# A two-layer tower on one core: earlier score tiles, spread Newton steps and swapped last blocks in the latent loop, and the experts' loop written out

### What does this kernel compute?

```python
def experts(x):                    # n = 2048 tokens, 8 experts, hidden width 256
    probs = softmax(xf @ Wr.T + br)
    top2_prob, top2_idx = top_k(probs, 2)
    comb = zeros((n, e)).at[arange(n)[:, None], top2_idx].add(top2_prob)
    h = gelu(einsum('nd,edh->enh', xf, W1) + b1[:, None, :])
    o = einsum('enh,ehd->end', h, W2) + b2[:, None, :]
    return einsum('ne,end->nd', comb, o)

def latent(x):                     # 8 groups x 16 heads, L = 100 latent rows, FF = 128
    ...                            # kc, vc: latent keys and values, 100 rows per group
    qk = einsum('bsghd,blgd->bghsl', q, kc) * (1.0 / DQK ** 0.5)
    att = softmax(qk, axis=-1)
    z = einsum('bghsl,blgd->bsghd', att, vc).reshape(b, s, G * H * DV)
    zn = _l2norm(z, G * H * DV) * wz_g1
    h1 = silu(zn @ wz_w1 + wz_b1)
    h1n = _l2norm(h1, 2 * FF) * wz_g2
    return silu(h1n @ wz_w2 + wz_b2)
```

### What does the change do?

In the latent phase score tiles are made 8, 7, 5 and 4 steps ahead (6, 6, 5 and 4 behind a block of three heads), and the shares and value products of the next group move to other steps. A Newton step of the inverse root takes three instructions instead of four; in the first batch its four steps stand five loop steps apart, both halves share one root of the norm, and the closing stages stand further apart. At the end the block order becomes (last five, half 0), (last three, half 0), (last five, half 1), (last three, half 1), and half 0's closing stages start four steps sooner. In the experts phase logits are made beside the transposes, the loop is unrolled, hidden products start without the routing weights, and the transposes and biases are placed inside the first pass; the low parts of W1 are made in four pieces.

```diff
         NC = B * S // BANK
+        TURNS, BIASES = {3: (0, 1), 4: (2, 3)}, {5: (0, 1), 6: (2, 3)}
...
         @block.gpsimd
         def _(e):
-            e.wait_ge(weights_in, 16 * 7)
-            nc.gpsimd.tensor_copy(w1_parts[:, 0], w1[:]).then_inc(w1_high, 1)
-            e.wait_ge(w1_high, START + 1)
-            nc.gpsimd.tensor_tensor(w1_parts[:, 1], w1[:], w1_parts[:, 0].bitcast(F32), ALU.subtract).then_inc(w1_ready, 1)
+            e.wait_ge(w1_in, 16)
+            e.wait_ge(norm.scaled, START + 4)
+            for i in range(4):
+                mine = slice(2 * i, 2 * i + 2)
+                nc.gpsimd.tensor_copy(w1_parts[:, 0, mine], w1[:, mine]).then_inc(w1_high, 1)
+                e.wait_ge(w1_high, START + i + 1)
+                nc.gpsimd.tensor_tensor(w1_parts[:, 1, mine], w1[:, mine], w1_parts[:, 0, mine].bitcast(F32), ALU.subtract).then_inc(w1_ready, 1)
...
+            def logits(g):
+                e.wait_ge(norm.xT_ready, START + g + 1)
+                for t in range(4 * g, 4 * g + 4):
+                    mm = e.matmul(ps_out[:, 0, 0, t * E:(t + 1) * E], xT[:, t * P:(t + 1) * P], wr[:], start=True, stop=True)
+                mm.then_inc(logits_ready, 1)
+
+            for g in range(NT // 4):
+                norm.turn(e, g)
+                if g == 1:
+                    e.wait_ge(router_in, 32)
+                if g >= 1:
+                    logits(g - 1)
+            logits(NT // 4 - 1)
...
+            def turn_weights(c):
+                if c == 0:
+                    e.wait_ge(comb_ready, START + 1)
                 if c >= 2:
                     e.wait_ge(combT_ready, START + c - 1)
                 for j in range(4):
                     mm = e.transpose(ps_t[0:E, c % 2, j * P:(j + 1) * P], comb[:, 4 * c + j, :], ident[:])
                 mm.then_inc(combT_turned, 1)
-            for c in range(NC):
-                e.wait_ge(combT_ready, START + c + 1)
+
+            def make_bias(c):
+                e.wait_ge(combT_ready, START + NC)
                 if c >= 2:
                     e.wait_ge(bias_added, START + c - 1)
                 for j in range(4):
                     t = 4 * c + j
-                    mm = e.matmul(ps_out[:, c % 2, j, :], combT[:, t * P:(t + 1) * P], b2[:], start=True, stop=True)
+                    mm = e.matmul(ps_t[:, c % 2, j * P:(j + 1) * P], combT[:, t * P:(t + 1) * P], b2[:], start=True, stop=True)
                 mm.then_inc(bias_ready, 1)
-            e.wait_ge(w1_ready, START + 1)
-            e.wait_ge(norm.xr_ready, START + NT // 4)
-            with e.Fori(0, NC) as c:
-                def out(x):
-                    e.wait_ge(hid_gelu, START + c * E + (x + 1))
-                    if x == 0:
-                        e.wait_ge(bias_added, START + NC)
-                    e.wait_ge(out_added, START + c * E + max(0, x - 1))
-                    for j in range(4):
-                        for k in range(2):
-                            mm = e.matmul(ps_out[:, x % 2, j, :], hid[:, x % 2, k, j * P:(j + 1) * P], w2[:, x, k, :],
-                                          start=(k == 0), stop=(k == 1))
-                    mm.then_inc(out_ready, 1)
-                for x in range(E):
-                    e.wait_ge(hid_gelu, START + c * E + max(0, x - 1))
...
+            def hidden(c, x):
+                n = c * E + x
+                if c == 0 and x % 2 == 0:
+                    e.wait_ge(w1_ready, START + x // 2 + 1)
+                if x == 0:
+                    e.wait_ge(norm.xr_ready, START + c + 1)
+                if n >= 2:
+                    e.wait_ge(hid_gelu, START + n - 1)
+                for k in range(2):
+                    for j, (w_part, x_part) in enumerate(PARTS):
+                        mm = e.matmul(ps_hid[:, x % 2, k, :], w1_parts[:, w_part, x, k * P:(k + 1) * P],
+                                      xr[:, x_part, c * BANK:(c + 1) * BANK], start=(j == 0), stop=(j == 2))
+                mm.then_inc(hid_ready, 1)
+
+            def out(c, x):
+                n = c * E + x
+                if n == 0:
+                    e.wait_ge(w2_in, 48)
+                    e.wait_ge(exp_asked, START + 1)
+                e.wait_ge(hid_gelu, START + n + 1)
+                if n >= 2:
+                    e.wait_ge(out_added, START + n - 1)
+                for j in range(4):
                     for k in range(2):
+                        mm = e.matmul(ps_out[:, x % 2, j, :], hid[:, x % 2, k, j * P:(j + 1) * P], w2[:, x, k, :],
+                                      start=(k == 0), stop=(k == 1))
+                mm.then_inc(out_ready, 1)
+
+            for n in range(NC * E + 1):
+                c, x = n // E, n % E
+                if n < NC * E:
+                    hidden(c, x)
+                if c == 0:
+                    for q in TURNS.get(x, ()):
+                        turn_weights(q)
+                    for q in BIASES.get(x, ()):
+                        make_bias(q)
+                if n >= 1:
+                    out((n - 1) // E, (n - 1) % E)
...
                         act = e.activation(hid[:, x % 2, k, :], ps_hid[:, x % 2, k, :], ACT.Gelu, bias=b1[:, x, k:k + 1])
                     act.then_inc(hid_gelu, 1)
+                    if c == 0:
+                        for q in TURNS.get(x, ()):
+                            e.wait_ge(combT_turned, START + q + 1)
+                            e.copy(combT[:, q * BANK:(q + 1) * BANK], ps_t[0:E, q % 2, :]).then_inc(combT_ready, 1)
...
+            def add_bias(q):
                 e.wait_ge(bias_ready, START + q + 1)
                 hv = h[:, 4 * q:4 * q + 4, :]
+                e.tensor_tensor(hv, ps_t[:, q % 2].rearrange("p (j d) -> p j d", j=4), hv, ALU.add).then_inc(bias_added, 1)
+                e.wait_ge(bias_added, START + q + 1)
+
+            for n in range(NC * E):
+                q, x = n // E, n % E
+                e.wait_ge(out_ready, START + n + 1)
+                e.wait_ge(out_added, START + n)
+                for j in range(4):
+                    t = 4 * q + j
+                    add = e.scalar_tensor_tensor(h[:, t, :], ps_out[:, x % 2, j, :], comb[:, t, x:x + 1], h[:, t, :], ALU.mult, ALU.add)
+                add.then_inc(out_added, 1)
+                if q == 0 and BIASES.get(x + 2):
+                    e.wait_ge(out_added, START + n + 1)
+                    for i in BIASES[x + 2]:
+                        add_bias(i)
...
-            LEAD = 7
+            LEAD = 8
...
-            steps = [(q, c, j) for q in range(FIVES) for c in range(2) for j in range(heads_of(q))]
+            blocks = [(q, c) for q in range(FIVES - 2) for c in range(2)] + [(q, c) for c in range(2) for q in (FIVES - 2, FIVES - 1)]
+            steps = [(q, c, j) for q, c in blocks for j in range(heads_of(q))]
             first_step = lambda q, c: steps.index((q, c, 0))
             begins = [first_step(q, 0) for q in range(FIVES)] + [K]
             adds = lambda n: sum(1 for q, c, j in steps[:n] if j < QH - 1)
-            KT = FIVES * TB
-            tile_of = lambda k: (k // TB, k % TB // 4, k % 4)
+            KT = 4 * len(blocks)
+            tile_of = lambda k: blocks[k // 4] + (k % 4,)
+            heads_in = lambda k: heads_of(tile_of(k)[0])
+            first_tile = lambda q, c: 4 * blocks.index((q, c))
             scored_at = []
             for k in range(KT):
                 q, c, i = tile_of(k)
-                behind = q > 0 and not full(q - 1 if c == 0 else q)
-                scored_at.append(first_step(q, c) - ((5, 5, 4, 3) if behind else (7, 5, 4, 3))[i])
+                behind = k >= 4 and heads_in(k - 4) < QH
+                scored_at.append(first_step(q, c) - ((6, 6, 5, 4) if behind else (8, 7, 5, 4))[i])
             scored = lambda n: [k for k in range(KT) if scored_at[k] == n]
             last_scored = lambda n: max(k for k in range(KT) if scored_at[k] <= n)
             finished = lambda n: [k - 1 for k in scored(n) if k > 0] + [KT - 1] * (n == scored_at[KT - 1] + 1)
-            wk_at = {begins[q - 1] - 1: q for q in range(1, FIVES)}
-            share_at = {(begins[q - 1] + heads_of(q - 1) - 1 if q else 2 - LEAD) + i: (q, i) for q in range(FIVES) for i in range(len(pieces(q)))}
-            wq_at = {(begins[q - 1] - 6 if q > 1 else 1 - LEAD): q for q in range(1, FIVES)}
-            vc_at = {begins[q - 1] + 1: q for q in range(1, FIVES)}
+            wk_at = {min(begins[q - 1], scored_at[first_tile(q, 0)]) - 1: q for q in range(1, FIVES)}
+            share_at = {}
+            for q in range(FIVES):
+                for i in range(len(pieces(q))):
+                    share_at[2 - LEAD + i if q == 0 else begins[q - 1] + ((1, 3) if q == FIVES - 1 else (3, 4, 8) if full(q - 1) else (1, 2, 4))[i]] = (q, i)
+            wq_at = {(begins[q - 1] - 7 if q > 1 else 1 - LEAD): q for q in range(1, FIVES)}
+            vc_at = {begins[q - 1] + (1 if full(q - 1) and q < FIVES - 1 else -1): q for q in range(1, FIVES)}
```

(126 more changed lines are left out.)

56 lines of the change are left out of this document (27 added, 29 removed).

### What does the profiler show before the change?

The page is one execution under the profiler, slowest core; times in us unless marked ns, Lnnn a source line. Parts: engine busy times, 40 slices in busy tenths (PEclk is TensorE's granted clock), DMA queues, the critical chain, the costliest instruction groups (busy, mean ns, idle before and its releaser), DMA issues.

```text
span 3178.9 us, 44887 instructions
## 1 busy us (share of the span) xinstructions
PE 2815.7 (89%) x14652; PEld 2271.3 (71%) x14652; DVE 2355.0 (74%) x4075; ACT 1759.1 (55%) x3401; POOL 2095.8 (66%) x1514
## 2 busy tenths in 40 slices
PE   1569989596999999779999999999988999999997
PEld 1446666485888888567777777778777777777775
DVE  1468988535666666668888888888888888888885
ACT  0268988244556565425555555555554555555553
POOL 5479978002777777427777777777666677777773
PEclk9879999698999999879999999999999999999998
DMA  1011100000000000101010100101000001110100
GB/s 45 23 37 24 26 20 14 27 0 27 1 1 1 1 1 1 49 31 43 31 45 31 46 31 33 43 31 43 31 31 31 31 33 44 37 46 31 46 18 7
DMA packets 44685, 86.91 MB, mean 27 GB/s; under 512 B 10676, under 2 KB 24780, under 8 KB 43824
## 3 DMA queue, kind: packets, MB, share of 16 engines
q1 hardware_dynamic: 42928, 81.00, 7.9%
q0 software_dynamic: 1536, 3.15, 0.4%
HBM read 64.44 MB, written 1.05 MB: 21 GB/s over the span
## 4 chain that ended last, share of the span: by engine, by line
PE 39%; issue 8%; POOL 6%; ACT 2%; DVE 2%; POOLq 0%; ACTq 0%; DVEq 0%
PE lat_ps_h L2077 14%; PE lat_ps_z L2088 8%; PE lat_ps_s L2027 8%; PE lat_ps_t L2056 6%; POOL lat_zz L1702 4%; PE lat_ps_s L2043 2%; PE lat_ps_s L2034 1%; POOL latm_att L1689 1%; ACT lat_zsq L1934 1%; POOL latm_wq L1665 0%; ACT latm_att L1917 0%; ACT latm_sc L1908 0%; POOL latm_vcg L1679 0%; DVE latm_top L1738 0%; DVE latm_sc L1743 0%
## 5 line engine op out<-in xcount | busy, mean ns | idle before, releaser
L1689 POOL TENSOR_TENSOR latm_att<-latm_sc,latm_tot 128x500 f32<-128x500 f32 (+1 forms) x416 | 421.5, 1013 | 486.2 <-DVE latm_tot L1752 485.7
L2077 PE MATMUL lat_ps_h<-latm_attT,latm_share 125*128 125x512 f32 (+1 forms) x2472 | 670.8, 406 | 10.5 <-DVE latm_attT L1758 10.3
L1702 POOL TENSOR_TENSOR lat_zz<-lat_zz,lat_zsq 128x512 f32<-128x512 f32 x508 | 656.3, 1292 | 19.4 <-ACT lat_zsq L1934 4.9
L1927 ACT CAST latm_attT<-lat_ps_t 125x512 fp32r<-125x512 f32 (+1 forms) x512 | 300.4, 587 | 649.9 <-PE lat_ps_t L2056 649.9
L2077 PEld LDWEIGHTS lat_ps_h<-latm_attT,latm_share 125*128 125x128 f32 (+1 forms) x2472 | 466.9, 190 | 121.3 <-DVE latm_attT L1758 13.8
L2088 PE MATMUL lat_ps_z<-latm_attT,lat_vc 100*128 100x512 f32 x1536 | 484.3, 424 | 0.0
L948 POOL TENSOR_SCALAR mha_probs<-mha_probs,mha_inv 128x1024 f32<-128x1024 f32 x128 | 364.5, 2849 | 121.9 <-DVE mha_inv L1169 121.8
L1758 DVE TENSOR_TENSOR latm_attT<-lat_ps_t,latm_attT 125x512 fp32r<-125x512 f32 (+1 forms) x512 | 351.2, 686 | 124.7 <-ACT latm_attT L1927 123.5
L2027 PE MATMUL lat_ps_s<-latm_wk,lat_xr 128*128 128x500 f32 (+1 forms) x1248 | 363.9, 401 | 13.9 <-DVE latm_share L1777 11.1
L2056 PEld LDWEIGHTS lat_ps_t<-ident,latm_att 128*125 128x125 f32 (+1 forms) x2048 | 283.5, 174 | 115.1 <-POOL latm_att L1689 52.8
L2056 PE MATMUL lat_ps_t<-ident,latm_att 128*125 128x128 f32 (+1 forms) x2048 | 317.3, 277 | 42.9 <-ACT latm_att L1917 18.8
(11 more groups left out here) (357 smaller groups left out, 4885.8 us busy)
## 6 DMA issues: line engine op xcount, KB each, us to landing
lat_w_in<-in_w_fives SPq DMA_DIRECT2D x52, 640.0 KB, 4.2
lat_wq_in<-in_wq_fives SPq DMA_DIRECT2D x52, 320.0 KB, 3.0
latm_share<-latm_share SPq DMA_DIRECT2D x200, 50.0 KB
ret_qk_head<-ret_qk_parts SPq DMA_DIRECT2D x256, 32.0 KB, 2.0
moe_w<-in_W SPq DMA_DIRECT2D x2, 1024.0 KB
ret_shared<-in_xpos_q SPq DMA_DIRECT2D x1, 1024.0 KB, 5.3
ret_shared<-in_xpos_k SPq DMA_DIRECT2D x1, 1024.0 KB, 4.7
latw_wkv<-in_Wkv SPq DMA_DIRECT2D x1, 1024.0 KB
```

The lines of the kernel that those rows point to most:

```text
L1689: nc.gpsimd.tensor_tensor(att[:, k % SLOTS].rearrange("p (j l) -> p j l", j=QH)[:, 0:n, 0:L], sc[:, u, 0:n * L].rearrange("p (j l) -> p j ...
L1702: nc.gpsimd.tensor_tensor(dst, dst, zsq[:, n % 2], ALU.add).then_inc(s["zz_added"], 1)
L1927: e.copy(attT[0:w, n % 2, 0], ps_t[0:w, :]).then_inc(s["attT_high"], 1)
L2077: mm = e.matmul(ps_h[:, f, c, :], share[0:w, q % 2, w_part, cols], attT[0:w, n % 2, a_part], start=(n % NS in (0, QH) and (a_part, w_part) ...
```

### How fast was the old version?

| what | value |
|---|---|
| median of 3 runs | 3175.82 us (3175.66 to 3178.82) |
| profiled execution, its own time | 3180.95 us |
| profiled execution, span in the trace | 3178.9 us |
| mean granted TensorE clock over the span | 0.954 |
| PE busy | 2815.7 us (89%) |
| DVE busy | 2355.0 us (74%) |
| POOL busy | 2095.8 us (66%) |
| ACT busy | 1759.1 us (55%) |

### What was expected?

TensorE was taken to bound the latent phase, so only its standstills could be won: 24 + 10 + 8 + 12 = 54 us, giving 3122 us. Range 3092 to 3152 us; faster by over 0.2% had a chance of 0.90.

### What happened to the run time?

Run time went down by 1.6%.

| | before | after |
|---|---|---|
| median | 3176.68 us (4 runs, 3175.66 to 3178.82) | 3128.36 us (4 runs, 3125.94 to 3130.13) |
| ratio to before | | 0.9842, 95% interval 0.983 to 0.9855 |
| profiled execution, span | 3178.9 us | 3124.1 us |

What follows compares the result with a forecast made beforehand.

Steps and rivals of the forecast that it cites:

- The passage: Passage from first to second batch: spreading closing work over more steps and shortening Newton chains wins 24 of about 30 us.
- The steady steps: Latent steady steps: scoring the last tile one step earlier removes about half of PE's 18.8 us copy waits, 10 us.
- The end: Last latent steps: half 0's closing chain no longer precedes half 1's sum of squares; with shorter Newton chains, 8 us.
- The experts: Experts phase: routing-weight wait of 7.4 us partly filled, pass-boundary waits of 5.2 us go, transposes and biases overlap; 12 us.
- POOL waiting for an attention slot: Latent blocks: tiles eight steps ahead with eight slots delay squares, 0.7 us in each of 104 blocks, 73 us; time 3195.

### Why the time came out near the forecast, and where its terms did not

The forecast was 3122 us and the time is 3128.36 us, but two of its four terms were far too small and two failed. By the profiled executions the two small ones gave 18.7 us more than forecast (9.2 and 9.5), the two failed ones 18.8 us less (7.8 and 11.0). That these cancel, and that the sum of 54 us came close to the 48.3 us of the medians, is luck.

The main cause: in the passage from the first batch to the second, the steps 240 to 480 went from 844.1 to 810.9 us in the profiled executions, -33.2 of -54.8. With the new closing work alone in the kernel before, the whole kernel went from 3181.28 to 3155.23 us and the passage to 820.0; with only the closing work put back to its old places in the changed kernel it took 3153.81 us, and the passage 26.5 us more. So most of the 33 is the closing work. The windows of the passage before and after (us; busy us of PE, PEld, DVE, ACT and POOL with their instructions; granted clock, DMA share, GB/s):

```profile
2198.80:3042.90 844.10, 798.40 (x3987) 644.49 (x3986) 701.62 (x1251) 467.45 (x970) 591.03 (x518) 0.98 0.10 35
2174.20:2985.20 811.00, 789.20 (x3990) 635.89 (x3988) 664.28 (x1227) 464.61 (x972) 585.89 (x518) 1.00 0.11 37
```

PE stood still for 45.7 us of it before (844.1 less 798.4) and for 21.8 us after. The other 9.2 us are busy time: the same work took less, with the mean granted clock up from 0.98 to 1.00.

**The passage, forecast 24 us: the mechanism was right, the size too small.** The forecast counted 148 missing matmuls in three stretches of 50 us, 30 us, and took 24 of them. Against the pace of the first 240 steps (786.6 us) the whole passage had lost 844.1 - 786.6 = 57.5 us, so the 30 us it counted were half of the loss; after, it still loses 26.5 us (810.9 - 784.4). The closing work alone gave 24.1 us; 9.1 more came with the earlier score tiles and the weights and shares that moved with them, which the forecast had not put here. It also gave the gain to the wrong cause in part: "spreads the same work over more steps". The small instructions of the Newton steps (128x4 or 128x8 elements) are not the same length at every place. On VectorE those of the first batch took 36.3 us before and 7.6 us after. Before, 35 of the 60 were held beside a working POOL and ended within 0.03 us of POOL's instruction; after, 6 of 36 were. With them at the same distance but moved to steps in which POOL works, all 36 were held: they took 28.9 us, the passage 10.7 us more, and the kernel 3140.81 us. The other part of the 26.5 us that the old places cost, some 16 (26.5 less 10.7), then goes with the Newton steps being five loop steps apart, the stages further apart and one norm root instead of two. That split is an estimate, and these three were not tried apart. The fused step (three instructions instead of four) is worth little: at the old places, 48 instructions instead of 60 took 35.0 us instead of 36.3.

**The steady steps, forecast 10 us: failed, 2.2 us in the first 240 steps.** The forecast took scoring a block's last tile one step earlier to halve PE's waits for ACT's copy of the last head. Those waits did go, but others took their turn. The waits of PE over 700 us of steady steps before:

```profile
PE lat_ps_t L2056 <- ACT latm_att L1917: 8.9, 21, 0.4
PE lat_ps_t L2056 <- issue: 4.4, 22, 0.2
```

and after:

```profile
PE lat_ps_s L2088 <- DVE latm_share L1833: 6.1, 21, 0.3
PE lat_ps_s L2088 <- DVE latm_wk L1827: 5.0, 22, 0.2
```

13.3 us became 11.1. One loop step of five makes no score tile and passes its PSUM bank through ACT and VectorE for the next weights; before, PE stood still there at the transposes, now it stands still one matmul group later, at the score tile that needs that bank.

**The end, forecast 8 us: failed, the end became longer.** The forecast had the first half's closing chain leave the last steps, and the wait of 4.4 us for the second half's sum of squares go. That wait went, but PE then waited 7.1 us at once for the second half's gate, where it had waited 2.8 before, and the chain moved into the last steps. From step 480 to the end it took 136.0 us before and 139.0 after (134.7 to 136.3 in three profiles with the old ending, 137.0 to 139.0 in four with the new one). The stretch behind the last step became shorter (38.0 to 32.3), the steps longer (98.0 to 106.7). Of these 8.7 us a wait of 3.9 us and the lower clock behind it (0.83 in the 10 us around it) are not the closing work's: the swap asks for the last group's query weights three steps after they are begun. Begun three steps earlier, steps 480 to 511 took 102.0 us and the end 133.7. With the old order of blocks and all else as changed, the kernel took 3126.11 us and the end 133.6. So without that wait the swap neither costs nor wins more than the 2 us by which two profiles of the changed kernel differ.

**The experts, forecast 12 us: right mechanism, too small; 21.5 us in the profiles and 19.9 with the experts changed alone.** The forecast's 12 us are about the sum of PE's waits, 7.4 and 5.2. It left out the logits, and named the overlap of transposes and biases without a price. All of it was work that PE did in front of the passes at a low clock (0.58 over the 22.3 us below). The timeline of PE before, from the logits to the first hidden products:

```profile
599.31 6.97 PE L762 MATMUL moe_ps_out<-moe_wr,xT 128*128 128x8 f32 x32 [1.38 <-ACT xT L198]
613.65 3.57 PE L769 MATMUL moe_ps_t<-ident,moe_comb 128*8 128x128 f32 x16 [7.37 <-DVE moe_comb L847]
617.16 4.48 PE L777 MATMUL moe_ps_out<-moe_b,moe_combT 8*128 8x128 f32 x32
621.57 4.37 PE L796 MATMUL moe_ps_hid<-moe_xr,moe_w_parts 128*128 x12
```

and after:

```profile
592.61 3.42 PE L771 MATMUL moe_ps_out<-moe_wr,xT 128*128 128x8 f32 x16
595.88 4.56 PE L810 MATMUL moe_ps_hid<-moe_xr,moe_w_parts 128*128 128x512 f32 x12
601.58 2.02 PE L824 MATMUL moe_ps_out<-moe_w,moe_hid 128*128 128x128 f32 x16 [1.14 <-ACT moe_hid L853]
...
608.03 1.03 PE L788 MATMUL moe_ps_t<-ident,moe_comb 128*8 128x128 f32 x8
```

Before, 22.3 us pass from the first logits (599.31) to the first hidden products (621.57): 7.0 of logits, 7.4 of waiting, 3.6 of transposes, 4.5 of biases. After, the hidden products follow on the logits at 595.88, which saves 15.3 us. The logits, made beside the transposes of the tokens, end 80.3 us behind the start of the last instruction of the phase in front instead of 87.0, which saves 6.7. From the first hidden product to the last expert matmul it takes 111.4 us against 110.0 before: PE is busy 5.5 us longer there with the transposes and biases (110.2 against 104.7), but stands still 4.1 us less (1.2 against 5.3). They are also shorter there: eight transposes take 1.03 us, where sixteen took 3.57.

**What might have made it slower did not come.** The forecast named POOL waiting for an attention slot, which was to delay the squares. In 700 us of steady steps after, PE waits for POOL nowhere, and POOL waits for VectorE alone (176.4 us, before 173.8).

### What carries over to other kernels?

Put small VectorE instructions where POOL is idle, not only far apart: their place decided between 7.6 and 28.9 us here. When a wait of a full engine is removed, look for the next wait on the same hand-over before counting it as gain. And when blocks are reordered, follow each preparation whose lead was counted from the old order.

### What did the runs show of the hardware?

VectorE instructions on 128x4 or 128x8 elements in SBUF take 0.16 to 0.17 us when POOL is idle and up to 1.2 us beside POOL's additions; with the closing work alone changed, one took 1.47 us beside a POOL instruction of 1.55 us. In all nine profiles, each Newton instruction of the first batch that took over 0.2 us ends within 0.03 us of the POOL instruction that was running. The Trainium skill, "SBUF — State Buffer", section "Who interferes with whom", says that a VectorE instruction with two SBUF inputs contends with a POOL instruction that reads SBUF, and its section "Terms" that the loser of the shared ports fully blocks. The trace agrees: a 128x4 multiply of two SBUF operands took 1.20 us beside a 1.27 us POOL addition. It was also new that the last instruction of the phases before the experts, the same code in all kernels, started anywhere between 515.3 and 522.3 us in the nine profiles. A difference of some 5 us between two totals can come from there, so such differences are read here from the steps.
